# Second cross-attention of a two-layer decoder: the division of the probabilities moves to GpSimd, and the scores run three tiles ahead

## The chip, the cores and the metric

The kernel runs on one core of a Trainium2 chip. The metric is the device time of one execution in microseconds (us), taken as the median of several runs. Five engines work side by side, each through its own list of instructions in the order written, and meet only at semaphores: TensorE (PE in the profile, with its weight loads as PEld), VectorE (DVE), ScalarE (ACT), GpSimd (POOL) and SyncE (SP), which issues most transfers.

## The reference

A decoder of two layers is computed over 2 x 1024 tokens of 256 numbers. Each layer has a self-attention, a cross-attention to 77 context rows and a feed-forward part, and a layer norm after each. The change touches the fifth of these six parts, the cross-attention of the second layer:

```
x = _layernorm(x + _L1_xattn_ref(x, ctx_1024, ctx_1024, L1_xattn_w_concat), axis=-1)

def _L1_xattn_ref(query, key, value, w_concat):      # 16 heads of 16 numbers
    q, k, v = _split_heads(query), _split_heads(key), _split_heads(value)
    scores = jnp.einsum('bhqd,bhkd->bhqk', q, k) / math.sqrt(d_k)
    attn = jax.nn.softmax(scores, axis=-1)
    ctx = jnp.einsum('bhqk,bhkd->bhqd', attn, v)
    return merge_heads(ctx) @ w_concat.T
```

So for each token there are 16 heads with 77 scores each, 1232 numbers in all, a softmax over each 77, and then values and a projection. Everything is float32.

## The kernel before

The parts run one after another, each in a block of its own with a barrier at its end. The part in question is the function `context_attention`. It works through NT = 16 tiles of 128 tokens; two tiles make a pair m, of which there are NM = 8. The tokens stand in the tile `X` in SBUF.

For a tile n the steps are these, with the helper that issues each:

- `turn_x` (PE, once a pair) transposes the tokens into PSUM, `copy_x` (ACT) copies them to `h_xT`.
- `scores` (PE) multiplies with the keys into `h_sc`, which has one buffer of four PSUM banks. It waits for `d_ready`, which says that VectorE has read the scores of the tile before.
- `shift` (DVE) takes the maximum of each head and writes scores minus maximum to `h_pr`, one of two buffers. It increments `d_ready`.
- `exps` (ACT) takes the exponential in place.
- `norm` (DVE) sums each head, takes the reciprocal and multiplies in place. It increments `p_ready`.
- `turn` (PE) transposes the probabilities in three chunks, q0 and q1 of four blocks and q2 of two, into `h_tb`, which has two PSUM banks used in turn. `copy_probabilities` (ACT) copies each chunk to `h_pT`. The order of uses of the two banks is written out in the list `uses`.
- `values` (PE, once a pair, in two parts: eight products in a loop step of even n, three in the odd one after it) makes the context, `copy_out` (ACT) copies it, `project` (PE) multiplies by the output weight into `h_acc`.
- `residual` (DVE, once a pair) adds `X` to `h_acc` and takes the mean and variance. `rstd_group` (POOL) makes the reciprocal deviation, and `residual_norm` (DVE) writes the new `X`.

PE's loop step n issues `scores(n + 1)`, one part of `values` of pair n // 2 - 1, the three `turn` chunks of tile n, in odd steps `project(n // 2 - 1)` between the second and the third chunk, and in even steps `turn_x` of the next pair at the end. DVE's loop step n issues `norm(n)`, `shift(n + 1)`, and then for pair m = n // 2 - 2 `residual(m)` where n is even and `residual_norm(m)` where it is odd. ACT's loop has `exps(n + 1)` between the copies of the second and the third chunk. POOL issues in its loop the loads of the weights of the next part (`load_mlp_weights`, four groups) and `rstd_group`.

Of the kernel before, what the change touches and what calls it, by code (L numbers as in the profile page):

```python
# [15 lines left out]
ALU = mybir.AluOpType  # L16
ACT = mybir.ActivationFunctionType
AX = mybir.AxisListType
P = 128
# [1167 lines left out]
def context_attention(nc, glob, w):  # L1187


    NM = NT // 2  # L1190
    LAST = FL - (FB - 1) * P
    scale = float(HD) ** -0.5
    with ExitStack() as stack:
# [1 line left out]
        keys, vals, wc = glob["h_keys"], glob["h_vals"], glob["h_wc"]  # L1195
        X, ident = glob["X"], glob["ident"]
        xT = c.sb("h_xT", [P, 2, KD, 2 * P])
        pr = c.sb("h_pr", [P, 2, FL])
        pT = c.sb("h_pT", [P, 2, FB, 2 * P])
        oT = c.sb("h_oT", [P, KD, 2 * P])  # L1200
        r = c.sb("h_r", [P, 2, D])
        mx = c.sb("h_mx", [P, 2, NH])
        sm = c.sb("h_sm", [P, 2, NH])
        st6 = c.sb("h_st6", [P, 2, 6])
        mv = c.sb("h_mv", [P, 2, 2])
# [2 lines left out]
        tb = c.ps("h_tb", [P, 2, 512])  # L1208
        ob = c.ps("h_ob", [P, KD, 2 * P])
        acc = c.ps("h_acc", [P, 2, D])  # L1210
        names = ["tb_ready", "tb_done", "s_ready", "d_ready", "e_ready", "p_ready", "o_ready", "o_done",
                 "acc_ready", "acc_done", "mv_ready", "rstd_ready"]
        s = dict(zip(names, c.sems(*["h_" + n for n in names])))
        uses = [("x", 0)]
        for n in range(NT):
            uses += [("q0", n), ("q1", n), ("q2", n)]
            if n % 2 == 0 and n // 2 + 1 < NM:
                uses.append(("x", n // 2 + 1))
        use = {u: i for i, u in enumerate(uses)}
        with nc.Block() as block:  # L1220
            @block.sync
# [2 lines left out]

            @block.gpsimd
            def _(pool):
                for m in range(NM):
                    if m < G:
                        load_mlp_weights(pool, glob, w, m)
                    rstd_group(pool, s, m + 1, mv, rstd, glob, 2)  # L1230

            @block.tensor
            def _(pe):
                def turn_x(m):
                    i = use["x", m]
                    if i >= 2:
                        pe.wait_ge(s["tb_done"], i - 1)
                    for k in range(KD):
                        for st in range(2):
                            at = (2 * k + st) * P  # L1240
                            t = pe.transpose(tb[:, i % 2, at:at + P], X[:, 2 * m + st, k * P:k * P + P], ident[:])
                    t.then_inc(s["tb_ready"], 1)

                def scores(n):
                    m = n // 2
                    pe.wait_ge(s["tb_done"], use["x", m] + 1)
                    if n:
                        pe.wait_ge(s["d_ready"], n)
                    for a in range(4):
                        rows = slice(64 * (a % 2), 64 * (a % 2) + 64)  # L1250
                        mm = pe.matmul(sc[:, a, 0:4 * S], xT[rows, m % 2, a // 2, n % 2 * P:n % 2 * P + P],
                                       keys[rows, n // (NT // B), a // 2], start=True, stop=True)
                    mm.then_inc(s["s_ready"], 1)

                def turn(n, q):
                    i = use[f"q{q}", n]
                    if q == 0:
                        pe.wait_ge(s["p_ready"], n + 1)
                    if i >= 2:
                        pe.wait_ge(s["tb_done"], i - 1)  # L1260
                    for blk in range(4 * q, min(4 * q + 4, FB)):
                        rows = P if blk < FB - 1 else LAST
                        t = pe.transpose(tb[0:rows, i % 2, (blk % 4) * P:(blk % 4) * P + P],
                                         pr[:, n % 2, blk * P:blk * P + rows], ident[:])
                    t.then_inc(s["tb_ready"], 1)

                def values(m, part):
                    if part == 0:
                        pe.wait_ge(s["tb_done"], use["q2", 2 * m + 1] + 1)
                        if m:  # L1270
                            pe.wait_ge(s["o_done"], m)
                    for v in range(8) if part == 0 else range(8, VS):
                        half = v // 5 if v < 10 else 1
                        blk = v - half
                        rows = P if blk < FB - 1 else LAST
                        mm = pe.matmul(ob[:, half], vals[0:rows, m // (NM // B), v], pT[0:rows, m % 2, blk],
                                       start=v in (0, 5), stop=v in (4, VS - 1))
                    if part == 1:
                        mm.then_inc(s["o_ready"], 1)

                def project(m):
                    pe.wait_ge(s["o_done"], m + 1)
                    if m:
                        pe.wait_ge(s["acc_done"], m)
                    for st in range(2):
                        for k in range(KD):
                            mm = pe.matmul(acc[:, st], oT[:, k, st * P:st * P + P], wc[:, k],
                                           start=k == 0, stop=k == KD - 1)
                    mm.then_inc(s["acc_ready"], 1)

                turn_x(0)
                scores(0)
                for n in range(NT):
                    m = n // 2 - 1
                    if n + 1 < NT:
                        scores(n + 1)
                    if m >= 0:
                        values(m, n % 2)
                    turn(n, 0)
                    turn(n, 1)  # L1300
                    if m >= 0 and n % 2:
                        project(m)
                    turn(n, 2)
                    if ("x", n // 2 + 1) in use and n % 2 == 0:
                        turn_x(n // 2 + 1)
                values(NM - 1, 0)
                values(NM - 1, 1)
                project(NM - 1)

            @block.scalar  # L1310
            def _(act):
                act.preload_act_table(ACT.Exp)

                def copy_x(m):
                    i = use["x", m]
                    act.wait_ge(s["tb_ready"], i + 1)
                    act.copy(xT[:, m % 2], tb[:, i % 2].rearrange("p (k n) -> p k n", k=KD)).then_inc(s["tb_done"], 1)

                def exps(n):
                    act.wait_ge(s["d_ready"], n + 1)  # L1320
                    act.activation(pr[:, n % 2], pr[:, n % 2], ACT.Exp, scale=scale).then_inc(s["e_ready"], 1)

                def copy_probabilities(n, q):
                    i = use[f"q{q}", n]
# [11 lines left out]
                    act.copy(oT[:], ob[:]).then_inc(s["o_done"], 1)  # L1336

                copy_x(0)
                exps(0)
                for n in range(NT):  # L1340
                    if n % 2 and n >= 3:
                        copy_out(n // 2 - 1)
                    copy_probabilities(n, 0)
                    copy_probabilities(n, 1)
                    if n + 1 < NT:
                        exps(n + 1)
                    copy_probabilities(n, 2)
                    if n % 2 == 0 and n // 2 + 1 < NM:
                        copy_x(n // 2 + 1)
                copy_out(NM - 1)  # L1350

            @block.vector
            def _(dve):
# [4 lines left out]
                    return a.rearrange("p (a h o) -> p a h o", a=4, o=1).to_broadcast([P, 4, 4, S])  # L1358

                def shift(n):  # L1360
                    q = n % 2
                    bank = sc[:, :, 0:4 * S].rearrange("p a (h s) -> p a h s", s=S)
                    dve.wait_ge(s["s_ready"], n + 1)
                    dve.tensor_reduce(mx[:, q].rearrange("p (a h) -> p a h", a=4), bank, AX.X, ALU.max)
                    dve.drain()
                    dve.tensor_tensor(by_head(pr[:, q]), bank, of_head(mx[:, q]), ALU.subtract)\
                        .then_inc(s["d_ready"], 1)

                def norm(n):
                    q = n % 2  # L1370
                    dve.wait_ge(s["e_ready"], n + 1)
                    e = pr[:, q].rearrange("p (h s) -> p h s", s=S)
                    dve.tensor_reduce(sm[:, q], e, AX.X, ALU.add)
                    dve.drain()
                    dve.reciprocal(sm[:, q], sm[:, q])
                    dve.drain()
                    dve.tensor_tensor(e, e, sm[:, q].rearrange("p (h a) -> p h a", a=1)
                                      .to_broadcast([P, NH, S]), ALU.mult).then_inc(s["p_ready"], 1)

                def residual(m):  # L1380
                    dve.drain()
# [9 lines left out]

                shift(0)
                for n in range(NT):
                    norm(n)
                    if n + 1 < NT:
                        shift(n + 1)
                    m = n // 2 - 2
                    if m >= 0:
                        if n % 2 == 0:
                            residual(m)  # L1400
                        else:
                            residual_norm(m)
# [1301 lines left out]
```

## Time and the profile before

| what | value |
|---|---|
| median of 3 runs | 2083.44 us (2078.59 to 2083.72) |
| the profiled execution | 2066.95 us, of which the span 2065.1 us |
| PE busy over the span | 1860.3 us (90%) |
| DVE busy over the span | 1260.9 us (61%) |
| ACT busy over the span | 766.4 us (37%) |
| POOL busy over the span | 292.2 us (14%) |
| the stage of the change | 1561.1 us (PE's first transpose) to 1705.8 us (VectorE's last norm) |

The stage is 7% of the span, so the shares over the whole kernel say little of it. Times within the trace are counted in us from the start of the span. A matmul of float32 shows as two instructions in the trace, so eight products of `values` are 16 rows.

### The profile page before, as it was taken

The page shows a single profiled execution, that of the slowest core. Times are in us where ns is not written, and L with a number is a line of the kernel's source. Part 1 is how long each engine was busy: PE and PEld are TensorE (multiplying, and loading weights), DVE is VectorE, ACT ScalarE, POOL GpSimd, SP SyncE. Part 2 cuts the span into 40 slices and gives each one's busy share as a digit, 9 for nine tenths or more (in the row PEclk, how much of TensorE's full clock was granted, in tenths as well). Part 3 has the DMA queues.
Part 4 walks back from the last instruction along what each step waited for, and adds up shares of the span by engine and source line. Part 5 has one row for each costly group of instructions (what it writes and reads, how often), then busy time and mean ns, then how long its engine had stood idle before and what let it go on. Part 6 is the DMA issues. An engine that isn't in the chain of part 4 may idle for free. (4 is left out here: it accounts for less than half of the span.)

```text
span 2065.1 us, 24569 instructions
## 1 busy us (share of the span) xinstructions
PE 1860.3 (90%) x8828; PEld 1260.1 (61%) x8828; DVE 1260.9 (61%) x1897; ACT 766.4 (37%) x1371; POOL 292.2 (14%) x294
## 2 busy tenths in 40 slices
PE   7999999999999759997899994999977878999997
PEld 5888873333333536666777773455555656878886
DVE  6434458888886447885533357677675974355363
ACT  4543327777776302223111210554433332122121
POOL 4102000000000010003610035344440100000000
PEclk9999998999999979997999997999987998999999
DMA  6213211111111301224822213100001500000000
GB/s 206 93 41 112 57 42 32 32 32 32 32 43 59 106 28 57 70 70 134 284 78 62 62 57 108 26 1 0 1 0 41 184 1 3 1 10 0 10 11 11
DMA packets 77055, 115.04 MB, mean 56 GB/s; under 512 B 13269, under 2 KB 58773, under 8 KB 76949
## 3 DMA queue, kind: packets, MB, share of 16 engines
q1 hardware_dynamic: 58261, 77.52, 12.2%
q0 software_dynamic: 13072, 31.00, 4.8%
q10 hardware_dynamic: 5616, 5.11, 0.7%
q8 instruction: 65, 1.06, 0.2%
q14 instruction: 41, 0.34, 0.1%
HBM read 86.02 MB, written 27.43 MB: 55 GB/s over the span
## 5 line engine op out<-in xcount | busy, mean ns | idle before, releaser
L648 DVE TENSOR_REDUCE at_nm<-at_s 128x1 f32<-128x1024 f32 x240 | 285.1, 1221 | 58.7 <-PE at_s L513 58.4
L633 ACT ACTIVATE at_prob<-at_s 128x512 f32<-128x512 f32 x512 | 270.5, 603 | 118.8 <-PE at_s L532 116.7
L2440 PE MATMUL i_hb<-i_h,mlp_w 128*128 128x512 f32 x1280 | 302.1, 398 | 2.3 <-DVE i_h L2539 2.3
L2440 PEld LDWEIGHTS i_hb<-i_h,mlp_w 128*128 128x128 f32 x1280 | 240.1, 190 | 63.4 <-DVE i_full L2561 5.7
L532 PE MATMUL at_s<-odd 49*128 49x512 f32 x512 | 205.9, 480 | 4.1 <-DMA odd<-at_nmp 1.3
L2090 PE MATMUL g_ch<-g_ws,g_hT 128*128 128x512 f32 (+1 forms) x448 | 182.6, 548 | 4.4 <-DVE g_qk L2209 3.3
L513 PE MATMUL at_s<-odd 48*128 48x512 f32 x480 | 174.0, 465 | 10.6 <-DVE at_nm L648 9.7
L513 PEld LDWEIGHTS at_s<-odd 48*128 48x128 f32 x480 | 80.6, 199 | 144.9 <-DVE at_nm L648 78.9
L546 PE MATMUL at_pv<-at_prob,V 128*17 128x512 f32 x1024 | 141.8, 627 | 0.2
L2537 DVE CAST i_h<-i_full 128x512 fp32r<-128x512 f32 x96 | 43.6, 454 | 148.1 <-ACT i_full L2524 145.2
L307 DVE TENSOR_TENSOR qkv_hid<-X,qkv_hid 128x512 fp32r<-128x512 f32 x96 | 90.9, 953 | 63.3 <-ACT qkv_hid L288 63.2
L2090 PEld LDWEIGHTS g_ch<-g_ws,g_hT 128*128 128x128 f32 x448 | 79.4, 192 | 76.6 <-issue 70.2
L284 ACT ACTIVATE X<-qkv_hb,qkv_b 128x512 f32<-128x512 f32 x96 | 66.3, 691 | 136.1 <-PE qkv_hb L209 108.3
L2524 ACT ACTIVATE i_full<-i_hb,i_sc 128x512 f32<-128x512 f32 x64 | 44.1, 690 | 187.4 <-PE i_hb L2440 187.4
L532 PEld LDWEIGHTS at_s<-odd 49*128 49x128 f32 x512 | 87.2, 196 | 41.3 <-ACT at_prob L633 32.4
L209 PE MATMUL qkv_hb<-qkv_xs,qkv_w 128*128 128x512 f32 x384 | 92.9, 399 | 15.2 <-DVE qkv_w L299 12.5
L1662 PE MATMUL f_gu<-f_egu,f_xgT 128*128 x312 | 98.9, 460 | 1.6 <-ACT f_xgT L1747 1.6
L209 PEld LDWEIGHTS qkv_hb<-qkv_xs,qkv_w 128*128 128x128 f32 x384 | 72.7, 192 | 33.8 <-issue 15.0
L1590 PE MATMUL f_gu<-f_XT,f_wgu 128*128 128x512 f32 (+1 forms) x288 | 73.1, 414 | 9.4 <-DVE f_sg L1865 8.8
L1001 PE MATMUL e_acc<-e_vals,e_pT 128*128 (+3 forms) x320 | 77.5, 390 | 4.4 <-ACT e_pT L1043 4.4
L964 PE MATMUL e_sc<-e_keys,e_xT 128*128 (+2 forms) x192 | 75.2, 544 | 6.8 <-ACT e_xT L1031 3.6
L2209 DVE SCALAR_TENSOR_TENSOR g_qk<-g_ch,g_ut 128x512 f32<-128x512 f32 x64 | 43.8, 684 | 57.3 <-ACT g_ut L2162 57.2
(314 smaller groups left out, 3098.9 us busy)
## 6 DMA issues: line engine op xcount, KB each, us to landing
odd<-scr_qk SPq DMA_DIRECT2D x192, 64.0 KB, 2.3
e_share<-in_mlp_shares_dram SPq DMA_DIRECT2D x16, 704.0 KB, 4.1
f_egu<-in_w_gu_dram SPq DMA_DIRECT2D x8, 704.0 KB
X<-in_w_dram SPq DMA_DIRECT2D x5, 1024.0 KB, 6.4
scr_slots_x<-f_zeros SPq DMA_DIRECT2D x39, 128.0 KB, 1.9
f_xg<-scr_slots_x SPq DMA_DIRECT2D x39, 128.0 KB, 2.4
scr_slots_y<-f_yo ACTq DMA_DIRECT2D x39, 128.0 KB, 2.6
scr_qk<-qkv_parts SPq DMA_DIRECT2D x8, 512.0 KB, 2.7
```

The lines of the kernel that those rows point to most:

```text
L209: mm = pe.matmul(out, lhs(a), rhs(b), start=k == 0 and i == 0, stop=k == last and i == 2)
L307: dve.tensor_tensor(hid[:, t % 2, m, 1], full[:, n % 2], hid[:, t % 2, m, 0].bitcast(F32), ALU.subtract).then_inc(hid_ready, 1)
L513: mm = pe.matmul(s1[:, n % 2, kh * 512:kh * 512 + 512], qs[q][at:at + KS, qt * P:qt * P + P], ks[q][at:at + KS, kh * 512:kh * 512 + 512], ...
L532: pe.matmul(s2[:, n % 3], ks[q][at:at + KR, kt * P:kt * P + P], qs[q][at:at + KR, qh * 512:qh * 512 + 512], start=True, stop=True).then_in ...
L546: mm = pe.matmul(pv[32 * j:32 * j + HD + 1, :], V[:, 2 * i + j // 2, kt], prob[:, (NQ * i + kt) % PB, j], start=kt == 0, stop=kt == NQ - 1)
L633: act.activation(prob[:, (NQ * i + kt) % PB, 2 * h + qh], s2[:, n % 3], ACT.Exp, scale=float(HD) ** -0.5).then_inc(p_ready, 1)
L648: dve.tensor_reduce(nm[:, a % 2, at:at + 1], s1[:, n % 2], AX.X, ALU.max, negate=True)\
L964: mm = pe.matmul(sc[:, a:z], xT[:, k, st * P:st * P + P], keys[:, ds(g // 2, 1), k, a:z].rearrange("p a n -> p (a n)"), start=i == 0, stop ...
L1001: mm = pe.matmul(acc[:, st % 2, 0:D], pT[0:rows, blk], vals[0:rows, ds(g // 2, 1), blk].rearrange("p a n -> p (a n)"), start=blk == 0, sto ...
L1662: mm = pe.matmul(gu[:, i % 2, u, 0:F], xgT[:, i % 2, k], egu[:, ds(e, 1), u, k].rearrange("p a f -> p (a f)"), start=k == 0, stop=k == KD - 1)
L2090: mm = pe.matmul(ch[:, n % RING, 0:WQ[q]], hT[:, p % 2, k, j // NQ], ws[:, k, q * 512:q * 512 + WQ[q]], start=k == 0, stop=k == KD - 1)
L2440: mm = pe.matmul(out, read(lhsT(part)), read(rhs(part)), start=k == 0 and part == 0, stop=k == last and part == 1)
```

## The change

The division of the probabilities leaves VectorE and becomes a multiplication on GpSimd, for all tiles but the last, whose multiplication stays on VectorE. `norm` is thereby cut to `sums`, and is issued behind the next tile's `shift` instead of ahead of it. Scores are issued three tiles ahead (`AHEAD`) instead of one, and `h_pr` has four buffers (`PR`). Two token pairs are turned at the start, `turn_x` stands ahead of the third `turn` chunk, and ACT issues `exps(n + 2)` at the head of its step. The loads of the next part's weights move on GpSimd to the odd steps 1 to 7.

```
-        uses = [("x", 0)]
+        uses = [("x", 0), ("x", 1)]
         for n in range(NT):
-            uses += [("q0", n), ("q1", n), ("q2", n)]
-            if n % 2 == 0 and n // 2 + 1 < NM:
-                uses.append(("x", n // 2 + 1))
+            uses += [("q0", n), ("q1", n)]
+            if n % 2 == 0 and n // 2 + 2 < NM:
+                uses.append(("x", n // 2 + 2))
+            uses.append(("q2", n))
...
             def _(pool):
-                for m in range(NM):
-                    if m < G:
-                        load_mlp_weights(pool, glob, w, m)
+                for n in range(NT):
+                    if n % 2 and n // 2 < G:
+                        load_mlp_weights(pool, glob, w, n // 2)
+                    if n < NT - 1:
+                        pool.wait_ge(s["sum_ready"], n + 1)
+                        e = pr[:, n % PR].rearrange("p (h s) -> p h s", s=S)
+                        pool.tensor_tensor(e, e, sm[:, n % 2].rearrange("p (h a) -> p h a", a=1)
+                                           .to_broadcast([P, NH, S]), ALU.mult).then_inc(s["p_ready"], 1)
+                    if n % 2 == 0 and n >= 4:
+                        rstd_group(pool, s, n // 2 - 1, mv, rstd, glob, 2)
+                for m in (NM - 2, NM - 1):
                     rstd_group(pool, s, m + 1, mv, rstd, glob, 2)
...
                 turn_x(0)
-                scores(0)
+                turn_x(1)
+                for n in range(AHEAD):
+                    scores(n)
                 for n in range(NT):
                     m = n // 2 - 1
-                    if n + 1 < NT:
-                        scores(n + 1)
+                    if n + AHEAD < NT:
+                        scores(n + AHEAD)
                     if m >= 0:
                         values(m, n % 2)
                     turn(n, 0)
                     turn(n, 1)
                     if m >= 0 and n % 2:
                         project(m)
+                    if n % 2 == 0 and n // 2 + 2 < NM:
+                        turn_x(n // 2 + 2)
                     turn(n, 2)
-                    if ("x", n // 2 + 1) in use and n % 2 == 0:
-                        turn_x(n // 2 + 1)
...
-                def norm(n):
+                def sums(n):
                     q = n % 2
                     dve.wait_ge(s["e_ready"], n + 1)
+                    if n >= 2:
+                        dve.wait_ge(s["p_ready"], n - 1)
                     dve.tensor_reduce(sm[:, q], e, AX.X, ALU.add)
                     dve.drain()
-                    dve.reciprocal(sm[:, q], sm[:, q])
-                    dve.drain()
-                    dve.tensor_tensor(e, e, sm[:, q].rearrange("p (h a) -> p h a", a=1)
-                                      .to_broadcast([P, NH, S]), ALU.mult).then_inc(s["p_ready"], 1)
+                    dve.reciprocal(sm[:, q], sm[:, q]).then_inc(s["sum_ready"], 1)
+                    if n == NT - 1:
+                        dve.drain()
+                        dve.tensor_tensor(e, e, ... ALU.mult).then_inc(s["last_ready"], 1)
...
                 shift(0)
                 for n in range(NT):
-                    norm(n)
                     if n + 1 < NT:
                         shift(n + 1)
+                    sums(n)
                     m = n // 2 - 2
                     if m >= 0:
                         if n % 2 == 0:
                             residual(m)
                         else:
                             residual_norm(m)
```

## Rows read from the trace of the kernel before

**Rows 1.** Stretches: length, busy PE, PEld, DVE, ACT, POOL, granted PE clock, DMA.

```profile
1604.00:1619.00 15.00, 13.28 (x75) 9.91 (x74) 13.64 (x18) 6.20 (x12) 1.82 (x3) 1.00 0.52 177
...
1562.00:1706.00 144.00, 113.79 (x558) 83.35 (x556) 113.13 (x136) 50.69 (x97) 11.01 (x21) 0.88 0.25 81
...
1690.00:1691.00 1.00, 1.00 (x7) 1.00 (x6) 0.00 (x0) 0.59 (x1) 0.00 (x0) 0.50 0.00 0
```

**Rows 2.** Timeline of VectorE, 1631 to 1650 us: start, duration, instruction, idle before.

```profile
1631.57 1.44 DVE L1373 TENSOR_REDUCE h_sm<-h_pr 128x16 f32<-128x1232 f32 x1 [0.65 <-ACT h_pr L1321]
...
1637.81 0.69 DVE L1383 TENSOR_TENSOR h_r<-h_acc,X 128x512 f32<-128x512 f32 x1
...
1639.58 1.40 DVE L1373 TENSOR_REDUCE h_sm<-h_pr 128x16 f32<-128x1232 f32 x1
...
1641.38 1.44 DVE L1377 TENSOR_TENSOR h_pr<-h_pr,h_sm 128x1232 f32<-128x1232 f32 x1
1642.74 1.44 DVE L1364 TENSOR_REDUCE h_mx<-h_sc 128x16 f32<-128x1232 f32 x1
1644.25 1.44 DVE L1366 TENSOR_TENSOR h_pr<-h_sc,h_mx 128x1232 f32<-128x1232 f32 x1
1645.61 0.73 DVE L1389 TENSOR_SCALAR X<-h_r,h_mv,h_rstd 128x256 f32<-128x256 f32 x2
1646.99 1.44 DVE L1373 TENSOR_REDUCE h_sm<-h_pr 128x16 f32<-128x1232 f32 x1 [0.65 <-ACT h_pr L1321]
```

**Rows 3.** Timeline of PE's matmuls, 1631 to 1684 us.

```profile
1631.59 1.31 PE L1251 MATMUL h_sc<-h_keys,h_xT 64*128 64x308 f32 x8
1632.83 3.72 PE L1276 MATMUL h_ob<-h_pT,h_vals 128*128 128x256 f32 x16
1636.39 1.04 PE L1263 MATMUL h_tb<-ident,h_pr 128*128 128x128 f32 x8
1637.66 0.44 PE L1263 MATMUL h_tb<-ident,h_pr 128*128 128x128 f32 x2 [0.24 <-ACT h_pT L1328]
1638.15 0.66 PE L1241 MATMUL h_tb<-ident,X 128*128 128x128 f32 x4
1640.07 1.31 PE L1251 MATMUL h_sc<-h_keys,h_xT 64*128 64x308 f32 x8 [1.27 <-ACT h_xT L1317]
...
1643.81 1.89 PE L1287 MATMUL h_acc<-h_wc,h_oT 128*128 128x256 f32 x8
1645.54 0.38 PE L1263 MATMUL h_tb<-ident,h_pr 128*128 128x128 f32 x2
```

**Rows 4.** Timeline of all engines, 1573 to 1604 us.

```profile
1583.49 2.42 PE L1251 MATMUL h_sc<-h_keys,h_xT 64*128 64x308 f32 x8 [0.48 <-DVE h_pr L1366]
...
1589.83 1.04 PE L1263 MATMUL h_tb<-ident,h_pr 128*128 128x128 f32 x8
```

**Rows 5.** Timeline of all engines, 1545 to 1574 us.

```profile
1543.21 2.88 POOL L2055 TENSOR_TENSOR g_prod<-g_vb,g_co 128x1024 f32<-128x1024 f32 x1
...
1567.02 1.44 DVE L1366 TENSOR_TENSOR h_pr<-h_sc,h_mx 128x1232 f32<-128x1232 f32 x1
...
1568.61 2.42 PE L1251 MATMUL h_sc<-h_keys,h_xT 64*128 64x308 f32 x8 [3.15 <-DVE h_pr L1366]
```

**Rows 6.** POOL's groups of instructions over the span: busy and mean, idle before.

```profile
L2053 POOL TENSOR_TENSOR g_out<-g_vb,g_co 128x1024 f32<-128x1024 f32 x8 | 15.7, 1964 | 68.0 <-DVE g_co L2252 68.0
```

**Rows 7.** Timeline of VectorE, 1540 to 1561 us, in the part before.

```profile
1541.37 2.97 DVE L2258 TENSOR_TENSOR g_out<-g_vb,g_co 128x1024 f32<-128x1024 f32 x1
...
1546.13 1.23 DVE L2263 TENSOR_TENSOR g_out<-g_out,g_prod 128x1024 f32<-128x1024 f32 x1 [1.80 <-POOL g_prod L2055]
```

**Rows 8.** Timeline of all engines, 1678 to 1730 us, the stage's end.

```profile
1689.15 1.97 PE L1263 MATMUL h_tb<-ident,h_pr 128*128 128x128 f32 x8 [4.42 <-DVE h_pr L1377]
...
1694.36 5.02 PE L1276 MATMUL h_ob<-h_pT,h_vals 128*128 128x256 f32 x22 [0.52 <-ACT h_pT L1331]
...
1705.08 0.73 DVE L1389 TENSOR_SCALAR X<-h_r,h_mv,h_rstd 128x256 f32<-128x256 f32 x2 [1.14 <-POOL h_rstd L730]
```

More of the change, by code:

```diff
@@ L1187, in context_attention @@
 def context_attention(nc, glob, w):
+    AHEAD = 3
+    PR = 4
     NM = NT // 2
@@ L1197, in context_attention @@
         xT = c.sb("h_xT", [P, 2, KD, 2 * P])
-        pr = c.sb("h_pr", [P, 2, FL])
+        pr = c.sb("h_pr", [P, PR, FL])
         pT = c.sb("h_pT", [P, 2, FB, 2 * P])
@@ L1201, in context_attention @@
         r = c.sb("h_r", [P, 2, D])
-        mx = c.sb("h_mx", [P, 2, NH])
+        mx = c.sb("h_mx", [P, NH])
         sm = c.sb("h_sm", [P, 2, NH])
@@ L1210, in context_attention @@
         acc = c.ps("h_acc", [P, 2, D])
-        names = ["tb_ready", "tb_done", "s_ready", "d_ready", "e_ready", "p_ready", "o_ready", "o_done",
+        names = ["tb_ready", "tb_done", "s_ready", "d_ready", "e_ready", "sum_ready", "p_ready", "last_ready", "o_ready", "o_done",
                  "acc_ready", "acc_done", "mv_ready", "rstd_ready"]
         s = dict(zip(names, c.sems(*["h_" + n for n in names])))
-        uses = [("x", 0)]
+        uses = [("x", 0), ("x", 1)]
         for n in range(NT):
-            uses += [("q0", n), ("q1", n), ("q2", n)]
-            if n % 2 == 0 and n // 2 + 1 < NM:
-                uses.append(("x", n // 2 + 1))
+            uses += [("q0", n), ("q1", n)]
+            if n % 2 == 0 and n // 2 + 2 < NM:
+                uses.append(("x", n // 2 + 2))
+            uses.append(("q2", n))
         use = {u: i for i, u in enumerate(uses)}
@@ L1256, in turn @@
                     i = use[f"q{q}", n]
-                    if q == 0:
+                    if q == 0 and n < NT - 1:
                         pe.wait_ge(s["p_ready"], n + 1)
+                    elif q == 0:
+                        pe.wait_ge(s["last_ready"], 1)
                     if i >= 2:
@@ L1263, in turn @@
                         t = pe.transpose(tb[0:rows, i % 2, (blk % 4) * P:(blk % 4) * P + P],
-                                         pr[:, n % 2, blk * P:blk * P + rows], ident[:])
+                                         pr[:, n % PR, blk * P:blk * P + rows], ident[:])
                     t.then_inc(s["tb_ready"], 1)
@@ L1320, in exps @@
                     act.wait_ge(s["d_ready"], n + 1)
-                    act.activation(pr[:, n % 2], pr[:, n % 2], ACT.Exp, scale=scale).then_inc(s["e_ready"], 1)
+                    act.activation(pr[:, n % PR], pr[:, n % PR], ACT.Exp, scale=scale).then_inc(s["e_ready"], 1)
                 def copy_probabilities(n, q):
@@ L1338, in _ @@
                 copy_x(0)
+                copy_x(1)
                 exps(0)
+                exps(1)
                 for n in range(NT):
+                    if n + 2 < NT:
+                        exps(n + 2)
                     if n % 2 and n >= 3:
@@ L1344, in _ @@
                     copy_probabilities(n, 1)
-                    if n + 1 < NT:
-                        exps(n + 1)
+                    if n % 2 == 0 and n // 2 + 2 < NM:
+                        copy_x(n // 2 + 2)
                     copy_probabilities(n, 2)
-                    if n % 2 == 0 and n // 2 + 1 < NM:
-                        copy_x(n // 2 + 1)
                 copy_out(NM - 1)
@@ L1360, in shift @@
                 def shift(n):
-                    q = n % 2
+                    q = n % PR
                     bank = sc[:, :, 0:4 * S].rearrange("p a (h s) -> p a h s", s=S)
                     dve.wait_ge(s["s_ready"], n + 1)
-                    dve.tensor_reduce(mx[:, q].rearrange("p (a h) -> p a h", a=4), bank, AX.X, ALU.max)
+                    dve.tensor_reduce(mx[:].rearrange("p (a h) -> p a h", a=4), bank, AX.X, ALU.max)
                     dve.drain()
-                    dve.tensor_tensor(by_head(pr[:, q]), bank, of_head(mx[:, q]), ALU.subtract)\
+                    dve.tensor_tensor(by_head(pr[:, q]), bank, of_head(mx[:]), ALU.subtract)\
                         .then_inc(s["d_ready"], 1)
-                def norm(n):
+                def sums(n):
                     q = n % 2
                     dve.wait_ge(s["e_ready"], n + 1)
-                    e = pr[:, q].rearrange("p (h s) -> p h s", s=S)
+                    e = pr[:, n % PR].rearrange("p (h s) -> p h s", s=S)
+                    if n >= 2:
+                        dve.wait_ge(s["p_ready"], n - 1)
                     dve.tensor_reduce(sm[:, q], e, AX.X, ALU.add)
                     dve.drain()
-                    dve.reciprocal(sm[:, q], sm[:, q])
-                    dve.drain()
-                    dve.tensor_tensor(e, e, sm[:, q].rearrange("p (h a) -> p h a", a=1)
-                                      .to_broadcast([P, NH, S]), ALU.mult).then_inc(s["p_ready"], 1)
+                    dve.reciprocal(sm[:, q], sm[:, q]).then_inc(s["sum_ready"], 1)
+                    if n == NT - 1:
+                        dve.drain()
+                        dve.tensor_tensor(e, e, sm[:, q].rearrange("p (h a) -> p h a", a=1)
+                                          .to_broadcast([P, NH, S]), ALU.mult).then_inc(s["last_ready"], 1)
                 def residual(m):
```

## The prediction, made before the run

> **What bounds the stage now.** I read the busy times by stretch first. In the stage's middle, with PE at full clock, VectorE is busy 13.64 of 15 us and PE 13.28; over the whole stage both have about 113 of 144 us [rows 1]. So two engines are nearly full, and the order in which they wait for each other decides. The reader should then go to VectorE's timeline. The pattern repeats every pair of tiles: the sum of one even tile starts at 1631.57, the next at 1646.99, a period of 15.42 us [rows 2]. Within it VectorE waits only 0.65 us for an exponential. The four long instructions (maximum, subtraction, sum, multiplication) take 1.44 us each per tile [rows 2]. So VectorE sets the pace today. PE's timeline shows where it stands still: before the scores, 1.27 us [rows 3].
>
> **The multiplication that leaves VectorE.** From its start to the next instruction's it costs 1.36 us [rows 2], 2.7 us a pair. On GpSimd no row shows it. The nearest from below is a product of 1024 columns with a factor per head, 1.96 us on average [rows 6], times 1232/1024 is 2.4 us. From above it is the same form at its longest, 2.88 us [rows 5], which gives 3.5 us. An estimate of 2.4 to 3.5 us a tile, then, against a period of 7.7 us a tile; with the root of the deviation GpSimd has room. It lies on the path only if `turn` waits for it, which I check below. I take 2.4 and keep 3.5.
>
> **The wait that comes in its place.** PE's step n now opens with `scores(n + 3)`, which waits until VectorE has done `shift(n + 2)`. VectorE does that shift in its own step n + 1. Before, PE's step n opened with `scores(n + 1)` and needed only `shift(n)`, from VectorE's step n - 1. So PE has slipped two tiles back against VectorE, while `residual` is where it was, in VectorE's step n = 2m + 4. It needs `project(m)`, which PE issues in its step 2m + 3. Before, VectorE reached `residual(m)` two of its own steps after it had released that PE step. Now it releases that PE step with `shift(2m + 5)`, does `sums(2m + 4)`, and in the same step asks for the product at that step's end. PE has not begun it. Behind the waiting `residual` on VectorE's queue stands the next `shift`, and PE's next step waits for exactly that shift. So once a pair the two engines run one after the other.
>
> **The length of a pair then.** Let S be the start of the scores in PE's odd step 2m + 3.
>
> - From S to the end of `project(m)`, at full clock: scores start at 1640.07, `project` at 1643.81, and it takes 1.89 us: 5.63 us [rows 3].
> - `residual` with its statistics, from 1637.81 to the next instruction at 1639.58: 1.77 us [rows 2].
> - The shift behind it: maximum 1642.74 to subtraction 1644.25, 1.51 us, and 1.44 us for the subtraction: 2.95 us [rows 2].
> - From the subtraction's end (1567.02 + 1.44 = 1568.46) to the next scores at 1568.61: 0.15 us [rows 5]; I allow 0.04 more for the signal from PE to VectorE, an estimate. Sum S to the even step's scores: 10.54 us.
> - PE's even step, full clock: scores and eight products, 1631.59 to 1636.39, 4.80 us; then two chunks, and after 1.27 us the third place in the bank order, at 1637.66 [rows 3]. That place is now `turn_x`, 0.66 us [rows 3], to 1638.32. The next odd step's scores need exactly this pair's copy (0.6 us with its signals, an estimate from the 0.59 us in which a chunk of that size is copied in [rows 1], third row). So 2.61 us after 1636.39, together 7.41 us.
>
> That is 17.95 us a pair at full clock, against 15.42 now. In this sum PE stands still from 5.85 us after S (the last chunk starts 5.47 after S and takes 0.38 [rows 3]) to 10.54, which is 4.7 us. In this stage a wait of 4.42 us was followed by eight transposes in 1.97 us instead of 1.04 [rows 8, 3], with the clock granted at 0.50, that is 1.2 GHz [rows 1]. What such a start costs: from scores to the first transposes 1583.49 to 1589.83, 6.34 us [rows 4], against 4.80. So 1.54 us more: 19.49 us a pair.
>
> VectorE's other work hides. In the even step PE takes 8.95 us; VectorE meanwhile does `sums` (1639.58 to 1641.38, 1.80 us), `residual_norm` 0.73 and a shift 2.95, 5.5 us [rows 2]. It has 3.5 us to spare. `turn` of an odd tile comes 18 us or so behind the sums of its tile, `turn` of an even one about as far, so a division of 3.5 us and even of 8 us is hidden. The weight loads on GpSimd issue ahead of a division with the same slack. Memory traffic is the same. The added `wait_ge` in `sums` is for a division two tiles back, long done. If the cover on GpSimd were gone, a late division would stop `turn` first and then everything on PE behind it.
>
> **A rule against the change.** An elementwise instruction of 1024 columns on VectorE took 2.97 us while GpSimd multiplied and another of that size 1.23 us without [rows 7, 5]. The Trainium skill, "SBUF — State Buffer", section "Who interferes with whom", says why: VectorE's second read port is GpSimd's too, and an instruction with two SBUF inputs, or in a two-port mode, waits for a GpSimd instruction to end, and the other way round. The trace agrees with its 2.97. By the row, with every elementwise instruction in the even step held, the cost is bounded at two divisions, 6.9 us, less the 3.5 us to spare; by nothing held it is 0. In the loop `shift` and `residual` read one operand from PSUM, unlike the row's, so I take 0. By the page only `residual_norm` could be held, up to 3.5 us, which the spare time covers: the sum would be the same.
>
> **Beginning and end.** Today the second tile's scores start at 1568.61 [rows 5]. They come 0.1 us later with the second `turn_x`. Now each tile's shift alternates with the next scores: 2.95 + 0.15 + 2.42 us at half clock. The subtractions of tiles 1, 2 and 3 end near 1574.1, 1579.7 and 1585.2. Tiles 4 and 5, on a warmer PE (1.31 us instead of 2.42, and 0.3 us of sums in the way once), end near 1590.0 and 1594.5 to 1595.5. PE's step 2 starts at 1590.1 and takes 7.41 to 8.95 us, so the first S (step 3) is at 1597.5 to 1599.0; I take 1598.2. Four pairs on, S of step 11 is at 1598.2 + 4 x 19.49 = 1676.2, and the scores of step 12 start 10.54 us later, at 1686.7.
>
> From there PE hardly waits: 6.34 + 1.58 (the chunks without `turn_x`, 1636.39 to 1637.66 and 0.31 from 1645.54 to the next scores, an estimate) for step 12. Step 13 has no scores: 1640.07 to 1645.54 less 1.24 for scores (1631.59 to 1632.83), 4.23 us, and 0.90 for a copy (0.38 of transposes and 0.52 idle [rows 3, 8]). Step 14: 3.56 us of products and 1.58. Step 15 and `project`: 4.23 and 0.90. The last products then start, today at 1694.36, and the stage ends at 1705.08 + 0.73 = 1705.81 [rows 8], 11.45 us on. Sum: 34.8 us, so the stage ends at 1721.5 instead of 1705.8: **15.7 us more**. The last tile's multiplication on VectorE ends some 2.5 us before `turn(15)` wants it.
>
> The profiled execution would go from 2066.95 to 2082.6 us. The runs' median, 2083.44, is 16.5 us above it; the addend belongs to work, not to that distance, so I put 15.7 on the median: **2099 us**, 0.75% slower. About 0.3% (6 us) is what a measurement of this kernel can tell from no change.
>
> **Rivals.**
>
> 1. *The wait is as I say, but PE keeps its clock.* Speaking for it: after 1.27 us idle the scores took 1.31 us at full speed [rows 3]. Against: 4.42 us idle was followed by the half clock [rows 8]. Each pair is 17.95, the first S 1597.5, the end part 1.54 shorter: 1597.5 + 71.8 + 10.54 + 33.2 = 1713.1, so 7.3 us more, 2091 us.
> 2. *Faster: `residual` doesn't stop VectorE*, because PE reaches `project` early enough. Then PE's own work is the bound: 7.41 and, from 1640.07 to 0.31 after 1645.54, 5.78 us, a pair of 13.19. VectorE's 15.42 less twice 1.36 fits under it. The end: 1597.5 + 52.8 + 5.78 + 33.2 = 1689.3, 16.5 us less, 2067 us. For it: the busy times alone promise it. Against: the order of the code, as above. PE's stop per pair would have to be under (1705.8 - 1689.3) / 5 = 3.3 us for the sign to turn; I have 4.7.
> 3. *GpSimd holds VectorE back*, or its division is far longer than the bounds. For it: the 2.97 us [rows 7]. Two whole divisions of 3.5 us held a pair, beyond the 3.5 us to spare, are 3.4 us more in each of four or five pairs: about 31 us more in all, 2114 us. Against: no instruction of the loop has the two SBUF inputs of that row.
>
> **How the numbers follow.** The forecast 0.79, its own range 2094 to 2104 (start and clock uncertain by 1.5 us each, the restart cost by 0.5 us a pair). Rival 1 0.11: its 7.3 us lies just above 6, so half of it counts as slower and half as the same. Rival 2 0.06, rival 3 0.04. Faster 0.06; same 0.055, rounded to 0.06; slower 0.88. The range takes in the forecast and rival 1, each with some 4 us for the spread of the median (2078.59 to 2083.72): 2087 to 2106.
>
> **What would show it.** In the new profile: idle time of VectorE before `h_r` ended by PE's `h_acc`, about 7 us in each of the five pairs before the last; idle time of PE before `h_sc` ended by VectorE's `h_pr`, about 4.7 us in the even steps, and scores at 2.4 us behind it. Sums of even tiles 19 to 20 us apart. POOL's multiplications 2.4 to 3.5 us. VectorE's long instructions still 1.44 us; if the subtraction is stretched while GpSimd multiplies, rival 3 is at work. The forecast is wrong if PE's idle before the even scores is under 3.3 us, or if the division exceeds some 8 us.

## The result, and the profile after

The changed kernel takes 2102.01 us (median of four runs, 2101.67 to 2107.74) against 2081.02 us for the kernel before (median of four, 2068.78 to 2083.72). The ratio, here and below that of the means, is 1.0119, with a 95% interval of 1.0084 to 1.0154: 1.2% slower. The forecast was 2099 us.

The stage is the better measure. In the profiled execution it runs from 1575.87 us (PE's first transpose) to 1740.48 us (the last norm, 1739.74 + 0.74): 164.6 us. Before it took 1705.81 - 1561.1 = 144.7 us. So the stage itself is 19.9 us longer, and the medians differ by 21.0. It also begins 14.7 us later, though the diff doesn't touch what runs ahead of it. The profiled execution of the kernel before, at 2066.95 us, lies 14.1 us below that kernel's median, and the changed kernel's, at 2101.67 us, beside its own; so most of this is scatter between executions. That none of it comes with the change is not shown.

First the stretches of the changed kernel: the stage, then single microseconds in one pair. The columns are those of [rows 1], with the transfer rate in GB/s at the end.

```profile
1575.80:1740.50 164.70, 119.97 (x560) 88.75 (x560) 100.10 (x121) 52.20 (x97) 45.17 (x36) 0.82 0.22 71
1682.00:1683.00 1.00, 0.00 (x0) 0.00 (x0) 0.94 (x1) 0.00 (x0) 0.69 (x1) 1.00 0.00 0
...
1686.00:1687.00 1.00, 1.00 (x5) 0.18 (x3) 1.00 (x3) 0.00 (x0) 0.80 (x1) 0.50 0.00 0
...
1689.00:1690.00 1.00, 1.00 (x4) 0.82 (x3) 0.96 (x1) 0.00 (x0) 0.00 (x0) 0.50 0.00 0
1690.00:1691.00 1.00, 1.00 (x6) 0.81 (x6) 0.97 (x1) 0.00 (x0) 0.00 (x0) 0.96 0.00 0
```

VectorE has 13 us less work than in [rows 1] (100 instead of 113), and yet the stage is longer: neither engine is nearly full any more. PE is busy 120 of 165 us, at a granted clock of 0.82 instead of 0.88. Who waits for whom is in the list of waits (us in total, times, longest):

```profile
POOL h_pr L1237 <- DVE h_sm L1395: 64.2, 15, 15.7
...
DVE h_r L1404 <- PE h_acc L1301: 48.6, 8, 7.7
...
PE h_sc L1263 <- DVE h_pr L1384: 35.0, 10, 5.0
```

The second and the third line are the two halves of the forecast: VectorE waits in `residual` for `project`, and PE waits in `scores` for `shift`. Not all of it is new: the five pairs before the last make up 34.9 of the 48.6 us and 23.6 of the 35.0 us, the rest lies at the stage's end and at its beginning. GpSimd's wait is harmless, for it is the engine with nothing to do. How the two engines take turns shows in the timelines of one pair. PE's matmuls first:

```profile
1674.25 1.31 PE L1263 MATMUL h_sc<-h_keys,h_xT 64*128 64x308 f32 x8 [0.40 <-ACT h_xT L1333]
...
1677.76 1.96 PE L1301 MATMUL h_acc<-h_wc,h_oT 128*128 128x256 f32 x8
1679.56 0.38 PE L1277 MATMUL h_tb<-ident,h_pr 128*128 128x128 f32 x2
1684.60 2.42 PE L1263 MATMUL h_sc<-h_keys,h_xT 64*128 64x308 f32 x8 [4.66 <-DVE h_pr L1384]
1686.95 5.25 PE L1290 MATMUL h_ob<-h_pT,h_vals 128*128 128x256 f32 x16
1692.04 1.04 PE L1277 MATMUL h_tb<-ident,h_pr 128*128 128x128 f32 x8
...
1694.65 1.31 PE L1263 MATMUL h_sc<-h_keys,h_xT 64*128 64x308 f32 x8 [0.41 <-ACT h_xT L1333]
```

Then VectorE's:

```profile
1671.07 1.43 DVE L1393 TENSOR_REDUCE h_sm<-h_pr 128x16 f32<-128x1232 f32 x1
1672.57 0.25 DVE L1395 RECIPROCAL h_sm<-h_sm 128x16 f32<-128x16 f32 x1
1679.76 0.69 DVE L1404 TENSOR_TENSOR h_r<-h_acc,X 128x512 f32<-128x512 f32 x1 [6.93 <-PE h_acc L1301]
...
1683.01 1.44 DVE L1384 TENSOR_TENSOR h_pr<-h_sc,h_mx 128x1232 f32<-128x1232 f32 x1
...
1686.04 2.58 DVE L1410 TENSOR_SCALAR X<-h_r,h_mv,h_rstd 128x256 f32<-128x256 f32 x2
```

VectorE finishes the sums at 1672.8 and stands 6.93 us at `residual`, until `project` is through. Only then does it come to the shift, whose end at 1684.45 releases PE, which has stood for 4.66 us. The next scores take 2.42 us instead of 1.31 and the products after them 5.25 instead of the 3.72 of [rows 3]: the granted clock is 0.50, the 1.2 GHz level, until 1690. From odd scores to odd scores the pair is 1694.65 - 1674.25 = 20.40 us. The first three were 20.19, 20.17 and 20.33.

Last, two groups of the stage (busy us, mean ns of one; idle before them). The first is the operation that no row of before could show, the second the one that answers to the norm in [rows 2]:

```profile
L1237 POOL TENSOR_TENSOR h_pr<-h_pr,h_sm 128x1232 f32<-128x1232 f32 x15 | 33.8, 2250 | 64.2 <-DVE h_sm L1395 64.2
L1410 DVE TENSOR_SCALAR X<-h_r,h_mv,h_rstd 128x256 f32<-128x256 f32 x16 | 15.1, 984 | 2.3 <-POOL h_rstd L730 2.3
```

The division takes 2.25 us on GpSimd. The norm of a pair took 0.73 us in [rows 2] and takes 2.58 at 1686.04 here. It ends at 1688.62, within 0.2 us of the end of the division that started at 1686.20.

### The profile page after: what moved, and what is told of

Read it like the earlier page. It is cut to its first block and busy times, and to the rows that moved or that the text cites. A ratio compares the mean times of both kernels' runs of the same rounds, so it can differ in the third digit from the quotient of the medians.

```text
span 2100.1 us, 24569 instructions
## 1 busy us (share of the span) xinstructions
PE 1880.6 (90%) x8828; PEld 1270.2 (60%) x8828; DVE 1249.1 (59%) x1882; ACT 766.6 (37%) x1371; POOL 325.8 (16%) x309
## 5 line engine op out<-in xcount | busy, mean ns | idle before, releaser
L532 PE MATMUL at_s<-odd 49*128 49x512 f32 x512 | 213.1, 498 | 4.0 <-ACT at_prob L633 1.3
L513 PE MATMUL at_s<-odd 48*128 48x512 f32 x480 | 181.7, 483 | 10.2 <-DVE at_nm L648 9.2
L513 PEld LDWEIGHTS at_s<-odd 48*128 48x128 f32 x480 | 85.0, 209 | 150.6 <-DVE at_nm L648 85.5
L546 PE MATMUL at_pv<-at_prob,V 128*17 128x512 f32 x1024 | 148.0, 653 | 0.1
L209 PE MATMUL qkv_hb<-qkv_xs,qkv_w 128*128 128x512 f32 x384 | 93.1, 400 | 15.6 <-DVE qkv_w L299 12.9
L209 PEld LDWEIGHTS qkv_hb<-qkv_xs,qkv_w 128*128 128x128 f32 x384 | 72.8, 192 | 34.2 <-issue 15.5
L782 POOL COPY c_xs<-ATT 128x256 f32<-128x256 f32 x16 | 5.8, 407 | 516.4 <-POOLq L469 516.4
```

What stands on the lines that cost most here:

```text
L209: mm = pe.matmul(out, lhs(a), rhs(b), start=k == 0 and i == 0, stop=k == last and i == 2)
L513: mm = pe.matmul(s1[:, n % 2, kh * 512:kh * 512 + 512], qs[q][at:at + KS, qt * P:qt * P + P], ks[q][at:at + KS, kh * 512:kh * 512 + 512], ...
L532: pe.matmul(s2[:, n % 3], ks[q][at:at + KR, kt * P:kt * P + P], qs[q][at:at + KR, qh * 512:qh * 512 + 512], start=True, stop=True).then_in ...
L546: mm = pe.matmul(pv[32 * j:32 * j + HD + 1, :], V[:, 2 * i + j // 2, kt], prob[:, (NQ * i + kt) % PB, j], start=kt == 0, stop=kt == NQ - 1)
```

## The experiments

My theory: the new wait comes from `residual` having stayed one VectorE step too early for a PE that now runs two tiles further back. The main rival: GpSimd's division is the trouble, by its length or by holding VectorE. All ratios are to the kernel before, on the same chip (its median 2077.65 us beside the first four, 2079.56 beside the others). Each stage length is that of one profiled execution. The four pairs run from the scores of PE's step 3 to those of step 11.

### `residual` one VectorE step later

```
-                    if n % 2 == 0 and n >= 4:                       # POOL
-                        rstd_group(pool, s, n // 2 - 1, ...)
+                    if n % 2 and 5 <= n < NT - 1:
+                        rstd_group(pool, s, (n - 5) // 2 + 1, ...)
...
-                    m = n // 2 - 2                                  # DVE
-                    if m >= 0:
-                        if n % 2 == 0:
+                    m = (n - 5) // 2
+                    if n >= 5:
+                        if n % 2:
                             residual(m)
```

> Edit: the changed kernel with residual(m) one VectorE step later (step 2m + 5 instead of 2m + 4) and residual_norm(m) in step 2m + 6. Theory (PE and VectorE run one after the other because residual asks for project(m) in the step that releases it): VectorE's wait before h_r (48.6 us) falls under 15 us, PE's wait for VectorE's subtraction before the scores (35.0 us) under 15 us, a pair takes 13.2 us (PE's own work) to 13.9 us (VectorE's, with residual_norm held by the division) instead of 20.3, and the stage 129 to 137 us instead of 164.6, below the 144.7 of the kernel before: some 0.4 to 0.8% faster than before. Rival (GpSimd's division is the cause, by its 2.25 us or by holding VectorE): a pair stays above 18 us, the stage above 155 us.

Measured: 2068.0 us, ratio 0.9948 (0.9918 to 0.9978). The stage is 135.0 us (1579.17 to 1714.12). VectorE's wait for `h_acc` is left in the last two pairs only, 8.0 us together, and three of the four pairs take 13.0 us. PE's wait for the shift is 15.0 us; 11.4 of it lie ahead of the first pair, as in the changed kernel. The second of the four pairs takes 19.79 us. The reason stands in the wait list, GpSimd's timeline and the list of transfers of this kernel (the last number is us from issue to landing):

```profile
DVE h_r L1404 <- PE h_acc L1301: 8.0, 2, 4.7
...
1616.98 0.91 POOL L868 DMA_DIRECT2D mlp_w<-in_h2T_dram  x1
...
1625.14 0.18 POOL L728 TENSOR_TENSOR h_rstd<-h_mv,eps 128x2 f32<-128x2 f32 x1
1632.73 0.72 POOL L730 TENSOR_TENSOR h_rstd<-h_rstd,mhalf 128x2 f32<-128x2 f32 x1 [7.40 <-issue]
...
mlp_w<-in_h2T_dram POOLq DMA_DIRECT2D x1, 4096.0 KB, 15.4
```

Between the two short instructions of `rstd_group` stands a drain, and it took 7.40 us where 0.15 to 0.40 us shows in the changed kernel. The 4 MB load that GpSimd had issued at 1616.98 was still moving: the DMA share was 1.03 from 1625.2 to 1631.2 and 0.07 in the 1.5 us after that, and the load landed at 1616.98 + 15.4 = 1632.4, just before the drain ended. Behind this, VectorE's norm waited (3.96 us), behind the norm the next shift, and behind that PE (3.58 us). So the theory holds, and the step moved onto a second wait that I had not seen.

### Division back on VectorE, the rest of the change kept

```
-                    if n < NT - 1:                                  # POOL
-                        pool.wait_ge(s["sum_ready"], n + 1)
-                        pool.tensor_tensor(e, e, sm ..., ALU.mult).then_inc(s["p_ready"], 1)
...
-                    dve.reciprocal(sm[:, q], sm[:, q]).then_inc(s["sum_ready"], 1)
+                    dve.reciprocal(sm[:, q], sm[:, q])
+                    dve.drain()
+                    dve.tensor_tensor(e, e, sm ..., ALU.mult).then_inc(s["p_ready"], 1)
```

> Edit: the changed kernel with the division of all tiles back on VectorE, behind the sums; scores three ahead, order and buffers stay. Theory: VectorE has about 7 us of wait in each pair and 2 us more in the other half, which take up the 2.9 us of multiplications; a pair stays at 19.5 to 21 us and the stage at 163 to 170 us, as slow as the change. Rival (the division on GpSimd is the cause): the stage falls to 150 us or less. residual_norm is back at 0.41 us an instruction, as no GpSimd instruction runs beside it.

Measured: 2103.36 us, ratio 1.0115 (1.0055 to 1.0174), the changed kernel's 1.0119 again. The pairs take 20.5 us. The stage is 168.0 us, 3.4 us more than the changed kernel's: 2.5 of them lie ahead of the first of the four pairs, 0.9 in the four together. The timelines of PE and VectorE show why 2.7 us more work a pair cost nearly nothing:

```profile
1655.77 1.31 PE L1258 MATMUL h_sc<-h_keys,h_xT 64*128 64x308 f32 x8 [0.40 <-ACT h_xT L1326]
1676.26 1.31 PE L1258 MATMUL h_sc<-h_keys,h_xT 64*128 64x308 f32 x8 [0.41 <-ACT h_xT L1326]
...
1653.93 1.44 DVE L1388 TENSOR_TENSOR h_pr<-h_pr,h_sm 128x1232 f32<-128x1232 f32 x1
1661.28 0.69 DVE L1394 TENSOR_TENSOR h_r<-h_acc,X 128x512 f32<-128x512 f32 x1 [5.91 <-PE h_acc L1294]
```

The multiplication fills part of the time in which VectorE waits anyway (5.91 us are left of 6.93). The norms are back at a mean of 408 ns. So the rival falls: without GpSimd's division the loss is the same. It also says that under this order the move of the division was worth little: 3.4 us of the stage, most of it before the pairs, and nothing that these medians tell.

### The wait of PE filled with products

Nine products that nobody reads are added on PE behind the last chunk of each odd tile from 3 to 11; nothing is left out.

```
+                    if n % 2 and 3 <= n <= 11:
+                        for _ in range(9):
+                            pe.matmul(ob[:, 0], ident[:], wc[:, 0], start=True, stop=True)
```

> Edit: the changed kernel with 9 products that nobody reads on PE in each of the five waits before the even scores (4.0 us of the 4.7 us), so that only the idle time is taken away, not the wait. If the half clock after the wait costs what the trace suggests (scores to first transposes 7.44 us instead of 4.80), a pair falls by 2.4 to 2.7 us to about 17.7 us and the stage by 12 to 14 us to 151 to 153 us. If the clock is no part of it, pair and stage stay at 20.3 and 164.6 us. VectorE's waits before h_r stay at 4 to 5 us a pair or more in either case, and the stage stays above the 144.7 us of before: the wait itself is the larger part.

Measured: 2084.4 us, ratio 1.0026 (0.9997 to 1.0055), the stage 152.2 us. PE's matmuls in this kernel:

```profile
1639.78 1.31 PE L1263 MATMUL h_sc<-h_keys,h_xT 64*128 64x308 f32 x8 [0.40 <-ACT h_xT L1336]
...
1645.31 4.05 PE L1324 MATMUL h_ob<-h_wc,ident 128*128 128x256 f32 x18
1650.13 1.31 PE L1263 MATMUL h_sc<-h_keys,h_xT 64*128 64x308 f32 x8 [0.78 <-DVE h_pr L1387]
...
1657.54 1.31 PE L1263 MATMUL h_sc<-h_keys,h_xT 64*128 64x308 f32 x8 [0.40 <-ACT h_xT L1336]
```

PE with more to do finishes sooner. The scores behind the products take 1.31 us, and the pairs from the second on 17.75 to 17.76: 2.65 us less than 20.40, with the same order and the same wait. That splits the loss. The half clock is up to 2.65 us a pair, and the wait alone still leaves the stage 7.5 us longer than before. The whole time, at 1.0026, is not told apart from the kernel before.

### Scores two tiles ahead instead of three

```
-    AHEAD = 3
+    AHEAD = 2
...
-                exps(1)                                             # ACT, ahead of the loop
-                    if n + 2 < NT:
-                        exps(n + 2)
+                    if n + 1 < NT:
+                        exps(n + 1)
```

> Edit: the changed kernel with scores two tiles ahead instead of three (and the exponentials one step later, which that order needs). Theory: PE's step 2m + 3 is now released one VectorE step ahead of residual(m), so the wait before h_r goes (under 15 us in all); a new, smaller wait comes in its place, of the odd step's transposes for the division (sums and division end 4.2 us after the scores start, wanted at 2.6): a pair of 14 to 15.5 us, the stage 134 to 145 us. Rival (division on GpSimd is the cause): the stage stays above 155 us.

Measured: 2062.92 us, ratio 0.992 (0.9896 to 0.9945), the stage 128.4 us, the four pairs 12.55, 12.64, 13.48 and 13.49 us. From the list of waits:

```profile
DVE h_r L1403 <- PE h_acc L1301: 7.1, 2, 4.7
...
PE h_tb L1277 <- POOL h_pr L1237: 4.6, 5, 1.5
```

This moves the same distance from PE's side: PE's step is released one tile earlier, and `residual` stays where it was. VectorE's wait for `h_acc` is 7.1 us, in the last two pairs. Pairs and stage came out better than the 14 to 15.5 us and 134 to 145 us that I had expected. What I had feared, `turn` waiting for GpSimd, is 4.6 us over the whole stage (longest 1.5).

### The first edit, with two loads issued behind the root

To the first experiment's edit this one adds:

```
-                    if n % 2 and n // 2 < G:
+                    if n in (1, 3):
                         load_mlp_weights(pool, glob, w, n // 2)
...
                     if n % 2 and 5 <= n < NT - 1:
                         rstd_group(pool, s, (n - 5) // 2 + 1, ...)
+                        if n < 9:
+                            load_mlp_weights(pool, glob, w, n // 2)
```

> Edit: e1_residual_later with the third and fourth weight load of GpSimd issued behind the root of the deviation of the same step instead of ahead of the division. In e1 one of the four pairs took 19.8 us instead of 13.0: between the two halves of the root, at GpSimd's drain, 7.4 us passed while the two 4 MB loads that it had issued were still moving. Theory (a drain on GpSimd waits for loads it has issued itself): the 7.4 us go, all four pairs take 13.0 us, and the stage falls from 135.0 to 127.5 to 129 us, 0.7 to 1% faster than before. Rival (the 7.4 us were an accident of that execution, or come with the first root whatever the loads do): a wait of several us stays before the root, and one pair stays near 19 us.

Measured: 2063.64 us, ratio 0.9889 (0.9837 to 0.994), the stage 129.1 us. Of the two loads that the expectation names, the first had landed in the first edit's kernel at 1607.12 + 13.6 = 1620.7, so only one was still moving. The longest stop in `rstd_group` is now 1.22 us, and all pairs are 13.02 to 13.03 but the last, 13.48. That these two loads made the whole kernel faster than the first edit did is not shown: the two intervals overlap. PE hardly stands still any more:

```profile
1640.25 1.31 PE L1265 MATMUL h_sc<-h_keys,h_xT 64*128 64x308 f32 x8 [0.40 <-ACT h_xT L1335]
...
1645.55 0.38 PE L1279 MATMUL h_tb<-ident,h_pr 128*128 128x128 f32 x2
1645.87 1.31 PE L1265 MATMUL h_sc<-h_keys,h_xT 64*128 64x308 f32 x8
...
1653.27 1.31 PE L1265 MATMUL h_sc<-h_keys,h_xT 64*128 64x308 f32 x8 [0.40 <-ACT h_xT L1335]
```

The even scores, which waited 4.66 us in the changed kernel, follow the last chunk at once. PE's own work is the bound, with some 0.6 us a pair in which it waits for ScalarE's copies.

### The norm ahead of the sums

The edit before, with `residual_norm` ahead of `sums` on VectorE, out of the division's way:

```
+                    if n >= 6 and n % 2 == 0:
+                        residual_norm((n - 5) // 2)
                     sums(n)
```

> Edit: e5 with residual_norm ahead of sums in VectorE's step instead of behind it, so that it no longer starts together with GpSimd's division. Theory (residual_norm is held to the division's end, 2.57 us for two instead of 0.73, but VectorE has the time to spare): the two take 0.73 us again, and pair (13.0 us) and stage (128 us) stay within 1 us, as PE's own work sets the pair. Rival (being held costs time on the path): the pair falls by up to 1.8 us, the stage by up to 8.

Measured: 2063.07 us, ratio 0.9908 (0.9875 to 0.9941), the stage 126.4 us. The norm's mean falls from 987 to 424 ns:

```profile
L1412 DVE TENSOR_SCALAR X<-h_r,h_mv,h_rstd 128x256 f32<-128x256 f32 x16 | 6.1, 424 | 3.6 <-POOL h_rstd L730 3.6
```

The last of the four pairs falls from 13.48 to 13.02 us, and as much goes between it and the scores of step 12; the other pairs stay at 13.02. So the held norm had cost 0.46 us twice. The other 1.8 us of the 2.7 lie ahead of the first pair, which the edit doesn't touch. PE's step 2, from scores to first transposes, took 4.79 us here at a granted clock of 1.00 and 6.44 us in the kernel before this edit, where the clock was 0.50 from 1606 to 1608. A difference of under 2 us between two stages can thus be the clock of one execution. The interval overlaps the one before, and which of the two is faster stays open.

### The order alone: the edit with moved loads, division on VectorE

The division goes back as in the second experiment, on top of the later `residual` and the moved loads.

> Edit: e5 with the division of all tiles on VectorE: the new order and the residual one step later, without GpSimd's division. It tells what the division on GpSimd is worth once nothing waits. VectorE then has two shifts (5.9), two sums with division (6.4), residual 1.8 and residual_norm 0.7 us, 14.8 us a pair, more than PE's 13.0: a pair of 14.6 to 15 us, the stage 135 to 141 us, between the 144.7 of before and e5. If the division on GpSimd were worth nothing, the stage would be that of e5, 128 us.

Measured: 2074.72 us, ratio 0.9959 (0.9935 to 0.9982), the stage 136.6 us. The pairs are 13.03, 14.09, 14.68 and 14.67, and PE waits for the shift 19.9 us in all:

```profile
PE h_sc L1260 <- DVE h_pr L1379: 19.9, 12, 3.6
```

Without GpSimd's help VectorE sets the pace again. Between this kernel and the one with the division on GpSimd lie 136.6 - 129.1 = 7.5 us; between the kernel before and this one 144.7 - 136.6 = 8.1 us. These are differences of single stages; the intervals of the two ratios, 0.9837 to 0.994 and 0.9935 to 0.9982, just overlap.

## Why the prediction was right, and where its size was off

**The wait that comes in its place** is there, at the place that was named. Forecast: VectorE idle before `h_r` about 7 us; measured 6.93 in the pair shown. PE idle before the even scores 4.7 us; measured 4.66. From S to the even step's scores 10.54 us; measured 1684.60 - 1674.25 = 10.35. Two edits that have only this distance in common, `residual` one step later and scores one tile less ahead, each took the wait away in all but the last two pairs.

That the total came within 3 us of 2099 is luck in part. The 15.7 us were added to a median of 2083.44 us; with one more run that median is 2081.02, and the difference to it is 21.0 us. The forecast of the difference was 5.3 us short, of the stage's own 4.2.

**The mis-sized term is the restart at half clock.** I took 1.54 us from [rows 4], where scores and products took 6.34 us. In the changed kernel the same stretch is 1692.04 - 1684.60 = 7.44 us, against 4.80 at full clock: 2.64 us. The filled wait gives 2.65 by another way. Over the five pairs it is 2.11, 2.41, 2.56, 2.64 and 2.68 us, 2.43 as the mean of the four in the table below. The row that I had taken was one where PE had stood 0.48 us before it, not 4.7, and it isn't a restart at all. The clock had already been at half before it, during the ten transposes ahead of its scores:

```profile
1581.00:1582.00 1.00, 1.00 (x7) 1.00 (x6) 0.93 (x2) 0.32 (x1) 0.00 (x0) 0.50 0.00 0
```

It came back in the middle of the products. So the row shows only the rest of a stretch at half clock, a bound from below. For one from above I could have counted the products wholly at half clock, twice the 3.72 us of [rows 3]; they took 5.25.

**The sum.** In us, the first row as a time on the trace of the kernel before; so the 14.73 us by which this stage began later are taken off (1613.56 - 14.73):

| term | forecast | measured |
|---|---|---|
| first S | 1598.2 | 1598.83 |
| four pairs | 4 x 19.49 | 81.09, a mean of 20.27 |
| S to the scores of step 12 | 10.54 | 10.35 |
| from there to the stage's end | 34.8 | 35.48 |
| stage longer by | 15.7 | 19.9 |

The pairs carry 3.1 of the 4.2 us that were missing, the first S and the end 0.6 and 0.7. Without the restart a pair was forecast well: 17.95 us against 20.27 - 2.43 = 17.84. One step in it doesn't add up, the even step's 2.61 us behind the first transposes: its parts, 1.27, 0.66 and 0.6, give 2.53. Measured it is 1694.65 - 1692.04 = 2.61.

**The division** takes 2.25 us, below my 2.4 to 3.5. Scaling the 1024 columns of [rows 6] by 1232/1024 was too much even for the lower end. Since it was hidden on both counts, this had no effect.

**Held by GpSimd.** I took 0 for it, with the norm's 3.5 us as a bound by the page. The norm is indeed held: one of them took up to 2.34 us, the median 0.41. The Trainium skill, "SBUF — State Buffer", section "Who interferes with whom", counts `tensor_scalar` among the instructions that can take the port pair which VectorE shares with GpSimd, and says that the later one is blocked for the whole of the other's instruction. The trace agrees: the norm shown ends with the division, and are back at 0.41 us where the division is on VectorE or the norm stands ahead of the sums. The shift, with one operand in PSUM, was 1.44 us throughout, as I had it. And the cover was there: VectorE ended its next shift at 1690.03 + 1.44 = 1691.5, and PE's scores came at 1694.65.

**The rivals.** Rival 1, the wait without the half clock, said 17.95 us a pair and 7.3 us more; the kernel with the filled wait is that case, with 17.75 and 7.5. Rival 2, no stop at all, said 13.19 us a pair and 16.5 us less; with `residual` and the loads moved the pairs are 13.02 to 13.48 and the stage is 15.6 us shorter. So its arithmetic was right, and only its condition was not met. Rival 3, GpSimd as the cause, falls with the division put back on VectorE.

## What to carry to other kernels

When one engine is sent further ahead, count for each wait in the loop which step of the other engine releases it, and which instruction stands behind the waiting one. A step that was two iterations behind its producer, and now asks for it in the iteration that releases it, makes two engines run in turn; moving that step by one iteration turned a loss of 1.2% into a gain of 0.5%, or of 1.1% with two loads moved as well. Relieving an engine is worth little while it waits: moving the division off VectorE was worth 3.4 us of the stage under the one order, 2.5 of them before the pairs began, and 7.5 us under the other.

## What the runs showed of the hardware

- GpSimd's drain took 7.40 us where a 4 MB load issued by GpSimd 8 us earlier was still on its way, and at most 1.76 us in the three kernels with the last two loads issued behind it. In five of the experiments' kernels a drain began before such a load landed, and in each it ended 0.1 to 0.4 us after the landing: the drains of 7.40, 1.09, 1.22, 1.76 and 0.65 us in the first, fourth, fifth, sixth and seventh experiment (landing in the first at 1632.4, drain over by 1632.7; in the fifth at 1623.75 + 13.7 = 1637.4, drain over by 1637.6). That the drain waits for the load fits all five; I did not try it by itself.
- After a wait of 4.66 us the granted clock was 0.50 up to 1690, though PE was fully busy from 1684.6 on. After the 4.42 us of [rows 8] the same clock was granted for about 3.4 us of work. Even in one kernel, behind waits of 4.66 to 4.98 us, the cost differed from pair to pair, 2.11 to 2.68 us. Why is open.
- Parts that the diff doesn't touch moved by nearly as much as the effect. The stage began between 1561.1 and 1580.1 us in the profiled executions. From 400 to 600 us the granted clock was 0.93 in the kernel before and 0.86 in the changed one, with the same code. For a change in one stage its own length in the trace is therefore the sharper measure.
